# Window attention on one core: denominators from the same product as the numerators, and a new order of the attention step

## The diff under test

The value operand gets 16 extra columns for each head pair and key half, which hold the ones that mark each head's own rows. One product then gives 16 rows of numerators and 16 rows of denominators in a group of 32 rows, for each of four (image, column group) combinations in a column block of 49; the separate products with `den` are gone. A stream shuffle on VectorE copies the denominator rows onto the numerator rows of each group of 32 (196 columns), and the logarithm, the exponential and the normalisation go over 196 columns instead of 98. The projection weights `pT` are laid out for that row order, with zeros against the denominator rows, so the projection contracts 128 rows. The variance products swap rows so that the root is one instruction of 392 columns instead of four of 196, and the square is three instructions instead of one; `double` moves from ScalarE to GpSimd. The order within a pass changes on every engine, there is a third norm slot, the norm phases move to other passes, and the loop runs two passes longer.

```diff
@@ -42,11 +42,11 @@
-BLOCK_COLS = [("qP", P), ("kP", P), ("vBD", P), ("pBD", P), ("w1T", HID), ("w2T", 2 * C),
+BLOCK_COLS = [("qP", P), ("kP", P), ("vBD", P), ("pBD", P), ("pT", C), ("w1T", HID), ("w2T", 2 * C),
               ("n1g", 1), ("n1b", 1), ("qbP", 1), ("kbP", 1), ("vb", 1), ("pb", 1),
 COMMON_COLS = [("ident", P), ("centre", P), ("mean_ones", P), ("own_image", 2), ("own_head", QH), ("own_slot", 2 * HD),
-               ("den", 2 * 32), ("pg", 1), ("pbeta", 1)]
+               ("pg", 1), ("pbeta", 1)]
 TAIL_COLS = [("BBD", P), ("CBD", P), ("DBD", P), ("a", 1), ("bB", 1), ("bC", 1), ("bD", 1), ("cls", 1),
@@ -168,7 +168,7 @@
         self.k_bd = [sb(f"k_bd{i}", [P, 2, QH, TOK]) for i in range(2)]
-        self.v_bd = [sb(f"v_bd{i}", [PAIR, 8, 2 * 32]) for i in range(2)]
+        self.v_bd = [sb(f"v_bd{i}", [PAIR, 16, 2, 2 * HD]) for i in range(2)]
@@ -342,8 +342,10 @@
                     nc.gpsimd.memset(pat[:, first * CH:last * CH], 1.0).then_inc(ones_set, 1)
+                pool.wait_ge(common_there, 16)
                 for v in operands.v_bd:
-                    nc.gpsimd.memset(v[:], 0.0).then_inc(folds, 1)
+                    own_place = con("own_slot")[0:PAIR, :].unsqueeze(1).to_broadcast([PAIR, 16, 2 * HD])
+                    nc.gpsimd.tensor_copy(v[:, :, 1, :], own_place).then_inc(folds, 1)
@@ -403,15 +405,16 @@
         probT = [sb(f"probT{i}", [PAIR, NH, PAIR]) for i in range(2)]
-        lden, rden = sb("lden", [P, PAIR]), [sb(f"rden{i}", [P, PAIR]) for i in range(2)]
-        oT = [sb(f"oT{i}", [P, PAIR]) for i in range(2)]
+        den, lden, rden = ([sb(f"{n}{i}", [P, 4 * TOK]) for i in range(2)] for n in ("den", "lden", "rden"))
+        oT = [sb(f"oT{i}", [P, 4 * TOK]) for i in range(2)]
         ps_o = pb("ps_o", [P, 512])
-        NUM, DEN = slice(0, PAIR), slice(PAIR, 2 * PAIR)
+        OUT = slice(0, 4 * TOK)
+        DENOMINATORS = [16 + r % 16 for r in range(32)]
         SCORES, PROJ = slice(0, 2 * QH * TOK), slice(2 * QH * TOK, 2 * QH * TOK + TOK)
@@ -462,8 +465,8 @@
                         for f in range(2):
-                            r = slice(C * f, C * f + C)
-                            last = nc.tensor.matmul(ps_s[C * i:C * i + C, f, PROJ], wt(b, "pBD")[r, r], oT[s % 2][r, i * TOK:(i + 1) * TOK], start=True, stop=True)
+                            x = 2 * i + f
+                            last = nc.tensor.matmul(ps_s[C * i:C * i + C, f, PROJ], wt(b, "pT"), oT[s % 2][:, x * TOK:(x + 1) * TOK], start=True, stop=True)
                     last.then_inc(p_ps, 1)
@@ -489,19 +492,12 @@
                     wait(pe, o_ready, s)
-                    for i in range(2):
-                        for j in range(2):
-                            for f in range(2):
-                                for h in range(2):
-                                    at = 32 * (2 * f + h)
-                                    nc.tensor.matmul(ps_o[at:at + 32, i * TOK:(i + 1) * TOK], v_bd[s % 2][:, 4 * i + 2 * f + h, 32 * j:32 * j + 32],
-                                                     probT[s % 2][:, 4 * h + 2 * f + j, i * TOK:(i + 1) * TOK], start=(j == 0), stop=(j == 1))
-                    for j in range(2):
-                        for f in range(2):
-                            for h in range(2):
-                                at = 32 * (2 * f + h)
-                                last = nc.tensor.matmul(ps_o[at:at + 32, DEN], con("den")[0:PAIR, 32 * j:32 * j + 32],
-                                                        probT[s % 2][:, 4 * h + 2 * f + j, :], start=(j == 0), stop=(j == 1))
+                    for x in range(4):
+                        for h in range(2):
+                            for j in range(2):
+                                at = 32 * (2 * h + j)
+                                last = nc.tensor.matmul(ps_o[at:at + 32, x * TOK:(x + 1) * TOK], v_bd[s % 2][:, 4 * x + 2 * h + j, :, :].rearrange("p z e -> p (z e)"),
+                                                        probT[s % 2][:, 4 * h + 2 * (x % 2) + j, x // 2 * TOK:(x // 2 + 1) * TOK], start=True, stop=True)
                     last.then_inc(o_ps, 1)
@@ -529,10 +525,10 @@
                     pe.wait_ge(square_ready, u.n + 1)
-                    for q in range(2):
-                        for p in range(2):
-                            r = slice(C * p, C * p + C)
-                            last = nc.tensor.matmul(banks(u)[C * q:C * q + C, p, SECOND_HALF], con("mean_ones")[r, r], sq[u.n % 2][r, q, :], start=True, stop=True)
+                    for h in range(2):
+                        for f in range(2):
+                            r, at = slice(C * f, C * f + C), C * (f ^ h)
+                            last = nc.tensor.matmul(banks(u)[at:at + C, h, SECOND_HALF], con("mean_ones")[r, r], sq[u.n % 2][r, h, :], start=True, stop=True)
                     last.then_inc(var_ps, 1)
@@ -558,16 +554,17 @@
                         scores(s)
+                    if live(s - 1):
+                        values(s - 1)
                     if live(s - 2):
                     norms(s, 0)
-                    if live(s - 1):
-                        values(s - 1)
                     if live(s - 3):
                     norms(s, 1)
+                    norms(s, 2)
@@ -585,16 +582,20 @@
                 def inverse_denominators(s):
-                    act.wait_ge(o_ps, s + 1)
-                    nc.scalar.activation(lden[:], ps_o[:, DEN], ACT.Ln).then_inc(lden_ready, 1)
+                    act.wait_ge(shuffled, s + 1)
+                    nc.scalar.activation(lden[s % 2][:], den[s % 2][:], ACT.Ln).then_inc(lden_ready, 1)
                     act.wait_ge(lden_ready, s + 1)
                     wait(act, o_ready, s - 1)
-                    nc.scalar.activation(rden[s % 2][:], lden[:], ACT.Exp, scale=-1.0).then_inc(den_ready, 1)
+                    nc.scalar.activation(rden[s % 2][:], lden[s % 2][:], ACT.Exp, scale=-1.0).then_inc(den_ready, 1)
                     wait(act, var_ps, u.n - 1)
-                    nc.scalar.activation(sq[u.n % 2][:], banks(u)[:, :, FIRST_HALF], ACT.Square).then_inc(square_ready, 1)
+                    nc.scalar.activation(sq[u.n % 2][:, 0, :], banks(u)[:, 0, FIRST_HALF], ACT.Square)
+                    for f in range(2):
+                        own, other = slice(C * f, C * f + C), slice(C - C * f, 2 * C - C * f)
+                        last = nc.scalar.activation(sq[u.n % 2][other, 1, :], banks(u)[own, 1, FIRST_HALF], ACT.Square)
+                    last.then_inc(square_ready, 1)
@@ -603,15 +604,7 @@
                     wait(act, xn_ready, u.n - 1)
-                    for p in range(2):
-                        for q in range(2):
-                            last = nc.scalar.activation(rstd[u.n % 2][C * p:C * p + C, q, :], lnv[u.n % 2][C * q:C * q + C, p, :], ACT.Exp, scale=-0.5)
-                    last.then_inc(rstd_ready, 1)
-
-                def double(u):
-                    act.wait_ge(xn_ready, u.n + 1)
-                    own = xn[u.row % 2][:, :, u.half * NW // 2:(u.half + 1) * NW // 2, :, :]
-                    nc.scalar.activation(own[:, :, :, 1, :], own[:, :, :, 0, :], ACT.Copy).then_inc(doubled, 1)
+                    nc.scalar.activation(rstd[u.n % 2][:], lnv[u.n % 2][:], ACT.Exp, scale=-0.5).then_inc(rstd_ready, 1)
@@ -633,16 +626,15 @@
                     behind(s - 1, 1)
-                    roots(s - 1, 0)
+                    roots(s - 1, 1)
+                    behind(s - 1, 2)
+                    roots(s - 1, 2)
                     if live(s - 1):
                         exponential(s - 1)
-                    roots(s - 1, 1)
+                    behind(s, 0)
                     if live(s - 2):
                         inverse_denominators(s - 2)
-                    behind(s, 0)
-                    for u in plan.placed(s - 1):
-                        if u.which == 1:
-                            double(u)
+                    roots(s, 0)
                     if live(s - 1):
@@ -651,12 +643,17 @@
                 dve.wait_ge(eps_set, 1)
-                own_slot = con("own_slot")[0:PAIR, :].unsqueeze(1).unsqueeze(1).to_broadcast([PAIR, 8, 2, 2 * HD])
+                own_slot = con("own_slot")[0:PAIR, :].unsqueeze(1).to_broadcast([PAIR, 16, 2 * HD])
+
+                def spread_denominators(s):
+                    dve.wait_ge(o_ps, s + 1)
+                    wait(dve, lden_ready, s - 1)
+                    nc.vector.stream_shuffle(den[s % 2][:], ps_o[:, OUT], DENOMINATORS).then_inc(shuffled, 1)
                     dve.wait_ge(den_ready, s + 1)
-                    nc.vector.tensor_tensor(oT[s % 2][:], ps_o[:, NUM], rden[s % 2][:], ALU.mult).then_inc(o_ready, 1)
+                    nc.vector.tensor_tensor(oT[s % 2][:], ps_o[:, OUT], rden[s % 2][:], ALU.mult).then_inc(o_ready, 1)
@@ -672,9 +669,8 @@
                     wait(dve, o_ps, s - 1)
-                    dst = v_bd[s % 2][:].rearrange("p x (a e) -> p x a e", a=4)
```

(64 more changed lines are left out.)

## The program it belongs to

```python
def _swin_block(x, p, shift, rpi, amask):
    shortcut = x
    h = _layernorm(x, p['n1g'], p['n1b']).reshape(B, H, W, C)
    if shift > 0:
        h = jnp.roll(h, (-shift, -shift), axis=(1, 2))
    xw = _window_partition(h)                      # windows of 49 tokens
    qkv = (xw @ p['qkv_w'].T + p['qkv_b']).reshape(B_, N, 3, NH, HD).transpose(2, 0, 3, 1, 4)
    q, k, v = (qkv[0], qkv[1], qkv[2])
    attn = jnp.einsum('bhnd,bhmd->bhnm', q * SCALE, k)
    attn = attn + p['rpb'][rpi].transpose(2, 0, 1)[None]
    ...
    attn = jax.nn.softmax(attn, axis=-1)
    o = jnp.einsum('bhnm,bhmd->bhnd', attn, v).transpose(0, 2, 1, 3).reshape(B_, N, C)
    o = o @ p['proj_w'].T + p['proj_b']
    ...
    x = shortcut + h.reshape(B, H * W, C)
    y = _layernorm(x, p['n2g'], p['n2b'])
```

## The kernel as it stood

| | |
|---|---|
| median of three runs | 982.58 us |
| profiled execution | 984.61 us |
| its span | 982.8 us |
| busy share: TensorE, VectorE, ScalarE, GpSimd | 87%, 60%, 71%, 50% |
| scores (L454), eight instructions of one step | 0.91 us |
| bias (L665), maxima (L670), each on VectorE | 0.97 us |
| maxima subtracted (L741), GpSimd | 1.50 us |
| exponential (L580), ScalarE | 0.86 us |
| transposes (L485), of one step | 0.88 us |
| copy of the transposed probabilities (L585), ScalarE | 0.82 us |
| output normalised (L659), 98 columns, VectorE | 0.25 us |
| 60 us to 300 us of the span: TensorE busy | 228.59 us |

### Profiler output for the unedited kernel

The page is one execution under the profiler, slowest core; times in us unless marked ns, Lnnn a source line. Parts: engine busy times, 40 slices in busy tenths (PEclk is TensorE's granted clock), DMA queues, the critical chain, the costliest instruction groups (busy, mean ns, idle before and its releaser), DMA issues. The chain is left out here.

```text
span 982.8 us, 31749 instructions
## 1 busy us (share of the span) xinstructions
PE 855.3 (87%) x13098; PEld 512.6 (52%) x13098; DVE 594.1 (60%) x1159; ACT 695.2 (71%) x1431; POOL 494.3 (50%) x548
## 2 busy tenths in 40 slices
PE   6689999999999698799999999996997688575997
PEld 2257666666667433577666766674333243232342
DVE  3557667667667212476666666673124799688438
ACT  4667888887887665778888878866654656473667
POOL 4158776776777000677677667771821367400000
PEclk9999999999999799899999999997998989786999
DMA  3000000000000000000000000000000000000003
GB/s 97 0 3 3 4 3 3 3 3 4 3 3 3 2 1 1 3 3 4 3 4 3 3 3 3 4 3 23 32 1 0 0 1 1 0 0 1 1 10 122
DMA packets 4087, 8.89 MB, mean 9 GB/s; under 512 B 835, under 2 KB 3113, under 8 KB 3945
## 3 DMA queue, kind: packets, MB, share of 16 engines
q1 hardware_dynamic: 3944, 6.86, 2.2%
HBM read 3.65 MB, written 3.21 MB: 7 GB/s over the span
## 5 line engine op out<-in xcount | busy, mean ns | idle before, releaser
L741 POOL TENSOR_TENSOR at_prob<-at_prob,at_mx 98x784 f32<-98x784 f32 x128 | 192.5, 1504 | 150.5 <-DVE at_mx L670 150.4
L665 DVE TENSOR_TENSOR at_prob<-at_ps_s,table 98x784 f32<-98x784 f32 x128 | 124.8, 975 | 148.7 <-PE at_ps_s L454 148.7
L585 ACT ACTIVATE at_probT<-at_ps_t 98x784 f32<-98x784 f32 x128 | 105.1, 821 | 79.6 <-PE at_ps_t L485 79.6
L670 DVE TENSOR_REDUCE at_mx<-at_prob 98x16 f32<-98x784 f32 x128 | 124.2, 970 | 4.4
L485 PE MATMUL at_ps_t<-common,at_prob 98*98 98x98 f32 x1024 | 113.3, 254 | 15.1 <-ACT at_prob L580 15.1
L454 PE MATMUL at_ps_s<-k_bd,q_bd 64*98 64x196 f32 x1024 | 119.3, 353 | 2.9 <-POOL k_bd L729 2.3
L580 ACT ACTIVATE at_prob<-at_prob 98x784 f32<-98x784 f32 x128 | 109.7, 857 | 8.8 <-POOL at_prob L741 7.1
L729 POOL TENSOR_TENSOR k_bd<-at_k_sb,common 128x392 f32<-128x392 f32 x128 | 109.3, 854 | 0.0
L485 PEld LDWEIGHTS at_ps_t<-common,at_prob 98*98 98x98 f32 x1024 | 87.6, 128 | 24.5 <-ACT at_prob L580 19.0
L454 PEld LDWEIGHTS at_ps_s<-k_bd,q_bd 64*98 64x98 f32 x1024 | 76.7, 165 | 35.8 <-issue 26.4
L608 ACT ACTIVATE at_rstd<-at_lnv 64x196 f32<-64x196 f32 x256 | 92.8, 363 | 2.4
(11 more groups left out here) (208 smaller groups left out, 1476.4 us busy)
## 6 DMA issues: line engine op xcount, KB each, us to landing
out<-res SPq DMA_DIRECT2D x14, 224.0 KB, 2.0
block_w<-in_blocks SPq DMA_DIRECT2D x2, 453.5 KB, 4.9
pat<-in_patches SPq DMA_DIRECT2D x12, 56.0 KB, 2.9
ew<-in_ew SPq DMA_DIRECT2D x1, 512.0 KB, 4.3
tail_w<-in_tail_w SPq DMA_DIRECT2D x1, 475.5 KB, 3.3
table<-in_biases SPq DMA_DIRECT2D x2, 150.1 KB
ew<-in_ew SPq DMA_DIRECT2D x1, 256.0 KB, 4.4
common<-in_common SPq DMA_DIRECT2D x1, 236.0 KB, 3.0
```

The source lines that it names most:

```text
L585: nc.scalar.activation(probT[s % 2][:].rearrange("p (h x) q -> p h (x q)", h=2), ps_t[0:PAIR, :, 0:4 * PAIR], ACT.Copy).then_inc(t_ready, 1)
L665: nc.vector.tensor_tensor(prob[s % 2][:], ps_s[0:PAIR, :, SCORES].rearrange("p h (f x) -> p h f x", f=2), own, ALU.add).then_inc(biased, 1)
L670: nc.vector.reduce_max(mx[s % 2][:], prob[s % 2][:].rearrange("p h f (j k) -> p (h f j) k", k=TOK), AX.X).then_inc(max_ready, 1)
L741: nc.gpsimd.tensor_tensor(scored, scored, mx[s % 2][:].unsqueeze(2).to_broadcast([PAIR, 2 * NH, TOK]), ALU.subtract).then_inc(shifted, 1)
```

## Expected

It took TensorE to bound the attention stages: 64 x 0.38 + 64 x 0.2 = 37 us, plus about 5 from norm chains, less 6 for extra passes, made 36 us off, so 947 us, range 925 to 970.

## Measured

The kernel now needs 4.3% less time.

The changed kernel takes 940.92 us (median of 4 runs, 937.93 to 943.48) against 982.89 us before; the ratio is 0.9567, with a 95% interval of 0.9533 to 0.9602. It is 42 us faster.

The account below looks back on a forecast made before the run.

Parts of the forecast that it names:

- TensorE sets the end of the attention stages: Attention stages: TensorE ends last, busy 228.59 of 240 us in the first at a granted clock of 1.00.
- The product drops 0.46 us a pass and the projection costs 0.08: TensorE, each attention step: dropped denominator products save 0.46 us, the 128-row projection gives back 0.08; net 0.38, at most 49 us.
- Half of the passes are plain and return 0.2 us each: Attention steps without norm work: counted as 64 of 128, falling from 3.49 to 3.3 us at best, returning 0.2 us each.
- a loop through the exponential and the transposes: Plain attention steps: scores, bias, maxima, shift, exponential, transposes take about 6.6 us for two steps.
- Shorter norm chains bring about 5 us: Layer norms, ScalarE: four 363 ns roots become one of some 0.5 us; shorter norm chains give about 5 us.
- two more passes at each stage's end for 6 us: End of each attention stage: two extra passes cost an estimated 3 us a stage, 6 us taken off the gain.
- The way to a slower kernel: gaps on TensorE, a falling clock, about 1000 us: Attention stages: VectorE's longer chain leaves TensorE gaps, its clock falls to half, about 1000 us; chance of slower 0.11.
- 37 us from the products: Attention steps, both kinds: 64 x 0.38 us with norm work plus 64 x 0.2 us plain, 37 us in all.

## Looking back

### Why the prediction was right in its time and wrong in its reasons

The forecast was 947 us, the measured time 940.9. The sum behind it put the gain in the wrong places, and its errors nearly cancelled.

**The main cause.** The largest part of the gain hangs on ScalarE's roots of the layer norms, which the title of the change does not name: one instruction of 128x392 (520 ns) in place of four of 64x196 (363 ns each), with the squares split in three. Put alone into the kernel before, roots and squares took it from 982.9 to 960.2 us, 23 of the 42 us. With roots, squares and the token copy put back as they were, and the rest of the change kept, the kernel took 1002.0 us, more than before; the token copy alone put back on ScalarE accounts for 9 of these 61 us (950.3). Before, four roots of 1.49 us in all stood ahead of the exponential in ScalarE's queue, and TensorE's transposes waited for it: of 1.69 us of idle time in a row of eight passes (34.57 us) this was 1.0, and another 0.6 were waits for norms that VectorE places once their roots are there. With roots, squares and the copy changed alone these waits were gone, TensorE stood idle 0.23 us a row, a row was 1.58 us shorter, and the kernel took 959.7 us, 25 less than before.

The other two parts depend on what they meet. On top of the short roots the new order brought 11 us (949.0), as TensorE was busy 31.95 us a row with the same products and not 32.76: how long a group of products holds its queue depends on its neighbours (variance products 0.39 us ahead of the projection, 0.49 ahead of values or scores). The merged product then brought 8 more (940.9). In the old order the merged product alone brought 11 us (973.5), the short roots on top of it only 6 (967.0), and the new order then 26, as it took TensorE's idle time from 2.02 to 0.45 us a row. The new order with the merged product but the old roots lost time, and the merged product cost 7 us when it was added to the short roots in the old order. So the 42 us can't be divided among the parts in one way; what the runs show is that the whole gain needs roots and order both, and that the merged product is worth 8 us where both are there.

The Trainium skill, page "ScalarE: Activation LUTs", section "What ACT_TABLE_LOAD costs", gives an activation with immediate scale and bias as 186 ns plus 0.833 ns for each element of a row. By that page 196 elements would take an estimated 349 ns and 392 elements 513 ns; the trace agrees, with 363 and 520 ns. Four roots of a quarter block each cost 4 x 363 = 1452 ns for the same elements as one of 520.

**TensorE sets the end of the attention stages.** Right. It was busy 228.59 of 240 us before and 234.46 after, at a granted clock of 1.00 both times.

**The product drops 0.46 us a pass and the projection costs 0.08.** Mis-sized. The numerators' last columns used to run out beneath the denominator products, so dropping those gave 0.34 us (0.83 to 0.49), and the projection went from 0.26 to 0.38. Net 0.22 instead of 0.38 by these two places, and less by a whole row: TensorE's busy time fell by 1.60 us a row of eight passes in the kernel before (0.20 a pass) and by 0.97 in the new order (0.12 a pass). What came of it was 11 us in the kernel before, where idle time grew from 1.69 to 2.47 us a row, and 8 in the changed one, where passes without norm work got longer.

**Half of the passes are plain and return 0.2 us each.** Wrong twice. Plain passes are those without norm work. In the repeating rows every pass holds norm work; plain passes are a few in the last row of each stage. And they got longer, 3.49 to 3.62 us, where 3.3 was forecast. The forecast counted a loop through the exponential and the transposes (its 6.6 us are 6.4 by its own durations, to no effect) and missed the one that bound: scores, values, attention product, shuffle, maxima, residual, next scores. The new order had put the values ahead of the attention product, and the shuffle ahead of maxima and residual. With the old products in the new order, which has no shuffle, the plain pass took 3.35 us, and with the shuffle moved behind the maxima 3.52.

**Shorter norm chains bring about 5 us.** This step, a number without working, failed most: 23 us from roots and squares alone, 25 with the copy. The forecast looked at the norm's own chain, whose waits were 0.6 us a row. The larger wait, 1.0 us a row, came because the roots stood ahead of the softmax's exponential in one queue. The Trainium skill, page "PSUM — Partial Sum Buffer", section "Engine vs sequencer instructions", says that ScalarE's queue is strictly first in, first out; the trace agrees: the exponential's operand was there at 198.31 us, and it began at 199.97, as the last root ended.

**The new order was counted as a cost alone, two more passes at each stage's end for 6 us.** Wrong. The new order brought 11 us on top of the short roots and 26 on top of short roots and merged product; its gain was left out without a reason. No cost of the passes shows either: from the last subtraction of maxima in the first stage to the first in the second it was 81.1 us before and 80.1 after, and from the last in the second to the end 314.0 and 313.0.

**The way to a slower kernel: gaps on TensorE, a falling clock, about 1000 us.** In the changed kernel it did not come about in the repeating rows, where idle time fell to 0.45 us and the granted clock stayed at 1.00. With the old roots and the rest of the change something like it did: gaps of 4.30 us a row, a granted clock of 0.91 in three rows of the first stage, and 1002.0 us. The gaps came from ScalarE's queue, not from VectorE's chain as feared, and they cost more than the clock: rows at 1.00 took 35.4 us against 31.4, those at 0.91 37.5 to 38.0. The gaps alone do not settle the clock, as five rows of the second stage had the same ones at 1.00.

The forecast took 37 us from the products, 5 from the norms and 6 off for the passes. That 36 came near 42 is luck: too much for the products stood against too little for the roots and nothing for the order.

What stays open is how the new order's worth divides among its pieces, the values ahead of the attention product, the norm phases, the third slot and the two passes; these were not tried apart, and the new order was not tried alone, with old products and old roots. How much of the order's gain each change of neighbours on TensorE brings is read from timelines too. That the shuffle's delay of the norm's placing is what turned the merged product into a loss in the old order is read from the timeline, and not shown by a run.

### What to carry to other kernels

Where one engine is full except for small gaps, look at what stands ahead of the awaited instruction in the releasing engine's queue, even if it belongs to other work: making 1.49 us of roots ahead of an exponential 0.52 took 23 us off. Work taken off a full engine is worth its own length only as long as the other queues keep up; an estimated 16 to 26 us of products (0.12 to 0.20 us in each of 128 passes) gave 8 to 11 us, or cost 7. Parts of one change should be tried in each other's absence before a gain is put down to the one in its title, since here their gains neither add up nor keep their signs.

### What the runs showed of the hardware

The granted clock changed the length of stretches that no edit touched. In a stretch at the start of the second attention stage the changed kernel ran at a granted clock of 0.50, which is 1.2 instead of 2.4 GHz, where before the same stretch had 0.84 (400 to 412 us); its first row there took 31.8 us against 29.2 in the first stage. This is not the new products' doing, as with the old products in the new order the same stretch (384 to 396 us) had 0.50 too. Before the clock fell TensorE had been busy 1.22 us of the 4 up to 368 us in the changed kernel, 1.60 of the 5 up to 397 us in the kernel before. In the change with the old roots it fell to 0.50 inside the first stage, at 263 us, where TensorE had been busy 6.54 of the 8 us ahead of it. And in the tail, in the same 40 us counted from the last subtraction of maxima, the changed kernel had 0.89 and the one with the old products 0.99. Windows view, the changed kernel:

```profile
376.00:388.00 12.00, 11.06 (x96) 7.35 (x104) 5.76 (x7) 4.95 (x9) 8.68 (x10) 0.50 0.00 1
```

```profile
748.00:788.00 40.00, 35.80 (x82) 16.91 (x83) 38.10 (x40) 25.51 (x60) 28.64 (x21) 0.89 0.00 1
```

and the new order with the old products:

```profile
761.00:801.00 40.00, 34.09 (x88) 16.07 (x86) 39.27 (x40) 27.61 (x61) 29.47 (x22) 0.99 0.00 1
```

From the last subtraction of maxima to the end the profiled execution of the first took 313.0 us, that of the second 308.1 us, with the same code but for the last attention passes. A difference of 5 us between whole kernels can come from there: in these two executions the attention stages differ by 12.9 us, more than the 8 us between the medians. Single parts are better read from a steady row than from the total.

The shuffle of 128x196 out of PSUM took 381 ns, near the 360 ns of the normalising multiplication of the same size; VectorE's next instruction began 0.27 us after the shuffle's start (280.74 and 281.01 us).
